# Row maxima two and a half units ahead of the scores, and Wout's low part three units later on GpSimd

## What was changed

In a step the first two of the four maxima products are now the third and fourth of unit u + 2, and the last two are the first and second of unit u + 3. The third and fourth maxima products of unit 2 leave the start and come in step 0. `output_rest` runs after units 4, 6, 8 and 10 of GpSimd's list instead of 1, 3, 5 and 7. Where the rows are transposed (RO for unit u + 2 at the end of step u) stays as it was.

```diff
     v = u + LEAD
-    order = [("M", v, 0), ("QK", u, 0), ("M", v, 1), ("QK", u, 1), ("AV", u - 1, 0), ("M", v, 2), ("QK", u, 2), ("M", v, 3), ("QK", u, 3)]
+    order = [("M", v - 1, 2), ("QK", u, 0), ("M", v - 1, 3), ("QK", u, 1), ("AV", u - 1, 0), ("M", v, 0), ("QK", u, 2), ("M", v, 1), ("QK", u, 3)]
     order += FILL_MID.get(u, [])
     order += [("S", v + 2, 0)]
...
 START += [("M", 1, 2), ("QP", 1, 1), ("M", 1, 3), ("S", 3, 0), ("TA", 0, 1), ("M", 2, 0), ("QP", 1, 2), ("M", 2, 1), ("TA", 0, 2), ("RO", 1, -1),
-          ("M", 2, 2), ("S", 4, 0), ("M", 2, 3), ("HOT", 1, 4), ("TA", 0, 3)]
+          ("S", 4, 0), ("HOT", 1, 4), ("TA", 0, 3)]
...
                 if u + STAGE_RING < UNITS:
                     query_stage(u + STAGE_RING)
-                if u in (1, 3, 5, 7):
-                    output_rest(u // 2)
+                if u in (4, 6, 8, 10):
+                    output_rest((u - 4) // 2)
                 elif u in (9, 11):
                     add_bout((u - 9) // 2)
```

## What the kernel has to compute

```python
x = x + _L0_xattn_ref(_layernorm(x), ctx_1024, ...)
x = x + _L0_ffn_ref(_layernorm(x), ...)
x = x + _L1_xattn_ref(_layernorm(x), ctx_1024, fside, fside, Wq, Wkv, Wout, bout)
x = x + _L1_ffn_ref(_layernorm(x), weight, bias)

def _L1_xattn_ref(x, ctx, pos_map, ctx_pos_map, Wq, Wkv, Wout, bout):
    q = (x @ Wq).reshape(b, n, 32, 16)
    k, v = jnp.split(ctx @ Wkv, 2, axis=-1)          # each reshaped to (b, 512, 32, 16)
    q = apply_axial_rope(q, pos_map)
    k = apply_axial_rope(k, ctx_pos_map)
    w = jax.nn.softmax(jnp.einsum('bqhd,bkhd->bhqk', q, k) * 16 ** -0.5, axis=-1)
    attn = jnp.einsum('bhqk,bkhd->bqhd', w, v).reshape(b, n, 512)
    return attn @ Wout + bout
```

## Where the time went without the edit

| what | value |
|---|---|
| time, median of 3 runs (lowest to highest) | 182.46 us (182.16 to 182.73) |
| the profiled execution's own time, and its span | 184.12 us, 182.3 us |
| spans of the eight cores | 176.7 to 182.3 us |
| PE busy, share of the span | 167.2 us, 92% |
| DVE busy | 133.8 us, 73% |
| ACT busy | 120.4 us, 66% |
| POOL busy | 88.9 us, 49% |
| maxima products (L584, x64), mean of one | 438 ns |
| maxima reduced (L1031, x64), mean of one | 682 ns |

### One profiled run, no edit

The page is one execution under the profiler, slowest core; times in us unless marked ns, Lnnn a source line. Parts: engine busy times, 40 slices in busy tenths (PEclk is TensorE's granted clock), DMA queues, the critical chain, the costliest instruction groups (busy, mean ns, idle before and its releaser), DMA issues.

```text
span 182.3 us, 3853 instructions; the slowest of 8 cores (176.7 to 182.3 us)
## 1 busy us (share of the span) xinstructions
PE 167.2 (92%) x1392; PEld 139.6 (77%) x1392; DVE 133.8 (73%) x246; ACT 120.4 (66%) x244; POOL 88.9 (49%) x164
## 2 busy tenths in 40 slices
PE   7869489969999999999997999899999999998984
PEld 6547278849999897799876777688888888887763
DVE  0849894699649785899152789799899898987472
ACT  3362587243499599999491548989889898776210
POOL 3039462399999701514110876877877811001230
PEclk9999978996999999999999999999999999999999
DMA  5799920295062460060015300000000000000002
GB/s 133 132 323 352 316 86 4 72 404 214 0 234 40 194 230 0 4 230 0 4 14 216 115 0 5 1 1 6 2 4 6 4 4 1 5 3 0 4 28 87
DMA packets 4210, 15.85 MB, mean 87 GB/s; under 512 B 480, under 2 KB 1248, under 8 KB 2784
## 3 DMA queue, kind: packets, MB, share of 16 engines
q1 hardware_dynamic: 4192, 15.62, 25.7%
HBM read 15.02 MB, written 0.52 MB: 85 GB/s over the span
## 4 chain that ended last, share of the span: by engine, by line
PE 55%; POOL 15%; ACT 13%; DVE 7%; DMA 5%; issue 3%; SPq 1%; POOLq 0%; ACTq 0%; DVEq 0%
PE banks L382 20%; PE banks L584 9%; PE banks L607 9%; PE banks L618 8%; DMA wkv<-in_wkv 5%; POOL kr L1132 4%; POOL rbuf L1124 4%; POOL kr L1129 3%; ACT w2h L703 3%; DVE xn L905 2%; PE banks L648 2%; PE banks L492 2%; POOL x L1203 2%; ACT kst L750 1%; PE banks L438 1%
## 5 line engine op out<-in xcount | busy, mean ns | idle before, releaser
L1031 DVE TENSOR_REDUCE nmx<-banks 128x1 f32<-128x512 f32 x64 | 40.8, 682 | 5.1 <-PE banks L584 5.1
L828 ACT ACTIVATE wt<-banks 128x512 f32<-128x512 f32 x64 | 34.8, 595 | 7.2 <-PE banks L607 6.4
L584 PE MATMUL banks<-kst,qst 128*128 128x512 f32 x64 | 27.7, 438 | 0.0
L607 PE MATMUL banks<-qst,kst 128*128 128x256 f32 x128 | 25.4, 288 | 0.5 <-ACT wt L828 0.5
L607 PEld LDWEIGHTS banks<-qst,kst 128*128 128x128 f32 x128 | 21.7, 188 | 3.8 <-ACT wt L828 1.2
L382 PE MATMUL banks<-x2h,w1h 128*128 128x256 f32 x64 | 18.9, 295 | 1.9 <-DVE x2l L911 1.9
L382 PE MATMUL banks<-x2l,w1h 128*128 128x256 f32 x64 | 18.7, 292 | 0.0
L382 PE MATMUL banks<-x2h,w1l 128*128 128x256 f32 x64 | 18.7, 292 | 0.0
L618 PE MATMUL banks<-wt,va 128*17 128x128 f32 x512 | 17.1, 274 | 0.6 <-ACT wt L828 0.6
L1138 POOL TENSOR_TENSOR kstg<-kr,kstg 128x256 fp32r<-128x256 f32 x8 | 8.2, 1025 | 18.7 <-ACT kstg L759 18.7
L1099 POOL TENSOR_TENSOR rstd<-veps,small_sb 128x1 f32<-128x1 f32 x8 | 4.4, 554 | 24.2 <-DVE veps L897 24.2
(11 more groups left out here) (178 smaller groups left out, 421.1 us busy)
## 6 DMA issues: line engine op xcount, KB each, us to landing
w1r<-in_w SPq DMA_DIRECT2D x4, 1024.0 KB, 13.8
w2r<-in_w SPq DMA_DIRECT2D x4, 1024.0 KB, 7.1
wkv<-in_wkv SPq DMA_DIRECT2D x2, 512.0 KB, 10.0
w1r<-in_l_wq SPq DMA_DIRECT2D x1, 1024.0 KB, 4.8
w2r<-in_l_wout SPq DMA_DIRECT2D x1, 1024.0 KB, 4.7
w2r<-in_l_wt SPq DMA_DIRECT2D x1, 1024.0 KB, 4.8
ct<-in_ctx SPq DMA_DIRECT2D x2, 256.0 KB, 5.1
x<-in_x SPq DMA_DIRECT2D x1, 512.0 KB, 9.9
```

Of the source, the lines that this page charges most:

```text
L584: pe.matmul(wait_bank(pe, "M", (u, n)), qst[:, u % RING, n // 2, n % 2, :], kst[:, 2 * q + n // 2, :], start=True, stop=True).then_inc(fil ...
L607: mm = pe.matmul(bank[number % SCORE_BANKS][:, pr * 2 * P:(pr + 1) * 2 * P], kst[:, 2 * q + pr, cols(n)], qst[:, u % RING, pr].rearrange(" ...
L828: act.activation(wt[:, number % WT_RING, :], bank[number % SCORE_BANKS], ACT.Exp, scale=float(HD) ** -0.5).then_inc(exp_done, 1)
L1031: dve.tensor_reduce(nmx[:, u, n:n + 1], group(dve, "M", (u, n)), AX.X, ALU.max, negate=True).then_inc(emptied("M", (u, n)), 1)
```

## Expected

The prediction took TensorE to bound the kernel where the change acts. Four waits for GpSimd, 3.2 us, plus 0.2 us from the start made 3.4 us more: 185.8 us, range 184.2 to 186.9.

## Measured

Change in run time: +2.4%.

The changed kernel takes 187.58 us (median of 10 runs, 185.51 to 188.65) against 182.68 us for the kernel before beside it (10 runs). In some executions the cores of one die show a lower granted clock and the time is longer: the medians have such executions among them, while the ratios with their intervals and the mean spans further down leave them out. The ratio is 1.0237, 95% interval 1.0186 to 1.0288. The kernel is slower, by about 0.0237 x 182.68 = 4.3 us (3.4 to 5.3); the two medians differ by 4.9. Forecast were 185.8 us and at most 186.9.

What follows compares the result with a forecast made beforehand.

Steps and rivals of the forecast that it cites:

- TensorE bounds these steps and can't make up a wait: Four attention steps: TensorE busy for all 13.60 us, 3.40 a step, so any wait lengthens the kernel.
- GpSimd's chain: GpSimd's even units with Wout's part: 4.48 us from split to next, wanted after 3.40, so 1.08 late with 0.3 to spare.
- its case for not slower: Row transposes: about 0.8 us more slack than read, none waits, and a shorter start: 182.0 us; chance of faster 0.06.
- Four waits of 0.8 us, 3.2 in all: Row transposes in TensorE's order: each waits 0.8 us for a late GpSimd split, four times, 3.2 us in full.
- Only GpSimd counted: Attention steps: the price of later maxima is on GpSimd; VectorE has gaps and gets no cost.
- The two moved products: Start: moving two maxima products behind the first scores costs nothing to about 0.5 us, taken as 0.2.
- too large first term: GpSimd's late splits in attention: four transpose waits of 0.8 us, 3.2 us in all.
- missing second: VectorE's part in the attention steps: no cost was forecast for it.

## Review

### Why the direction was right and the size was too small

The main cause: GpSimd splits a unit's maxima into two parts, and TensorE then transposes them into rows. With the maxima half a unit later, the split ends only about 0.3 us before TensorE wants the rows, where it had 2.1 us; with Wout's low part in GpSimd's already long even units, the next split then starts about 1 us late, and TensorE, which has no idle time in these steps, waits. That happens at four units and costs 2.46 us of the 4.15 that the traces show from unit 1's rows to the end. Putting Wout's part back on the odd units alone brought those four steps from 4.13, 3.96, 3.97 and 3.97 us back to 3.39 to 3.40; moving Wout's part alone, with the maxima in the old order, changed no step.

- **TensorE bounds these steps and can't make up a wait: right.** Four steps that took 13.60 us with TensorE busy throughout took 14.73 with 13.92 busy, at the same granted clock.
- **GpSimd's chain: right in mechanism.** The prediction had 4.48 us of GpSimd work from one split to the next, in the units with Wout's part; the timeline shows 4.40 to 4.42. It had 0.3 us to spare, and with Wout's part back on odd units the timeline shows 0.31 and 0.32 in two steps without a wait. So its case for not slower, 0.8 us of slack that it had overlooked, doesn't hold.
- **Four waits of 0.8 us, 3.2 in all: too much.** The first costs 0.74 us, close to the forecast, the three others 0.57 to 0.58. A wait also gives VectorE time to empty its queue: VectorE copies out unit 5's rows 0.39 us after the start of their late transpose, having stood idle for it, where it took up unit 3's after 0.57. In the step behind the wait, unit 6's split then starts 129.54 - 128.54 = 1.00 us ahead of its transpose, where unit 4's, ahead of any wait, started 122.01 - 121.19 = 0.82 ahead. The same delay of GpSimd then costs 0.18 us less. The prediction priced each wait from the undisturbed step and repeated it.
- **Only GpSimd counted: the step that failed.** The prediction read from four steps in the middle that VectorE has gaps, and put no cost to it. But the same loss of slack met two jobs of VectorE further on, which the prediction didn't look at: the ternary threshold, which now stands ahead of unit 14's last maxima, and the low part of the first output tile with its wait for ScalarE, which stands ahead of unit 15's. In the old order all maxima of those units were reduced before these jobs were reached. They cost 0.34 and 0.88 us: with Wout's part back and those two jobs moved behind the maxima, the two steps went from 3.81 and 4.14 us to 3.47 and 3.26. By subtraction, without these 1.22 us the median of 187.58 us would have been 186.4, within the range. The move itself isn't free: 0.5 us came back behind unit 15's rows, where the rows' DMA then landed late.
- **The two moved products, forecast at 0.2 us: about half of what they cost.** The stretch to unit 2's rows is 4.48 us before and after, as TensorE waits for ScalarE in it (0.5 us before, 0.9 after), and two idle products put back into the start cost nothing there (4.49 us). The products went into unit 15's step, which stays 0.38 us longer than before when VectorE's jobs are out of the way; that this is their price is read from the size and not shown by a run of its own.
- **The sum.** 2.46 (GpSimd) + 1.22 (VectorE) + 0.38 (products) = 4.06 us of the 4.15 between the traces; the timed ratio of 1.0237 is 4.3 us. The prediction had 3.2 + 0 + 0.2, so that its too large first term hid a part of the missing second. The remaining 0.1 us, behind unit 15's rows, was not followed up. Nor was the rest of the time: 182.68 + 4.15 = 186.8 us would lie just inside the range, and the median was 0.75 us above that; the ratio's interval leaves 3.4 to 5.3 us for the difference.
- **Engines getting in each other's way is not in it.** Wout's part took 1.28 to 1.30 us each time before and after the change, though it ran at other places beside VectorE. The Trainium skill (SBUF — State Buffer, Who interferes with whom) has VectorE and GpSimd share a pair of ports as a lock, but says that on this chip VectorE's `tensor_reduce` never contends there. The trace agrees: a reduced maximum takes 682 ns in both kernels. So the loss comes from the order of the work.

What the two VectorE jobs cost is shown only with Wout's part on the odd units; in the changed kernel itself their two steps have the same lengths within 0.01 us, so the parts were added. In no kernel did the half unit less of lead make any step shorter by more than 0.02 us.

### What to carry to other kernels

When a producer is moved closer to its consumer, list everything that any engine on the way (here VectorE, GpSimd) does between the two in any step, not only in the typical one: the new slack must hold against the longest of these jobs, and the exceptional steps at the ends of the loop come first. An engine that is half idle on average still stalls the busiest one if its work is bunched into every second unit; the slack, 2.1 us or 0.3, decides whether a 4.4 us unit in a 3.4 us step costs nothing or 0.6 us. And work moved out of a stretch in which its engine waits for another is not saved there (4.48 us before and after), and can lengthen the stretch that it goes to.
